# Gate projection, routing order, rank products and last-pair queries of an audio tower, rearranged

## The edit

- The gate's operands change places: the gate weights, padded with zeros to 32 columns, become the stationary operand, and each of the three row tiles gives a 32 x 128 block of the transposed logits, in the bank of the weighted sums beside them (columns 374 to 501), just ahead of the second weighted sums. VectorE copies the 96 x 128 block out, and one transpose brings the logits back with a token on each partition. The largest logit is then read from PSUM.
- The routing moves: gate from step 0 to 3, choice of the expert from step 2 to 5, rank from 4 to 6, placing from 5 to 7, second head transposes from 6 to 7, merge and statistics of the second normalisation from 7 to 8, its reciprocal root from 8 to 9, its rows from 9 to 10, their transposes from 10 to 11 and their copy from 11 to the next step 0; the scatters from 7 and 10 to 8 and 11.
- The rank is made of four products, over 32, 24, 16 and 8 columns, in place of nine over 8 columns each.
- The last pair's queries use two banks in turn as the first pair's do, and start a step later.

```diff
@@ -224,12 +224,13 @@
...
         xn2T = sb("xn2T", [128, PADDED])
-        logits = sb("logits", [128, RT, E])
+        gate_pad = sb("gate_pad", [128, 32])
+        lgT = sb("lgT", [32 * RT, 128])
         top = sb("top", [128, RT, 8])
...
         is_top = sb("is_top", [128, RT, E])
-        chosen = sb("chosen", [128, RT, E], BF16)
+        chosen = sb("chosen", [128, RT + 1, E], BF16)
         place = sb("place", [128, RT, E])
@@ -295,7 +296,13 @@
...
-            return pT1_ps if isinstance(b, int) and b == 0 and j in (1, 3, 5) else b_ps
+            if j not in (1, 3, 5) or not alone(b):
+                return b_ps
+            return pT1_ps if b == 0 else mix_ps
+
+        def alone(b):
+
+            return isinstance(b, int) and b in (0, PAIRS - 1)
...
@@ -552,7 +559,7 @@
...
                               .then_inc(s["x_squared"], 1)
-                    if n == 8 and runs(d):
+                    if n == 9 and runs(d):
                         wait_apart(gp, s["mean2"], d * RT + RT, s["filled"])
@@ -573,7 +580,7 @@
...
                               .then_inc(s["z_added"], 1)
-                    if n == 7 and runs(e):
+                    if n == 8 and runs(e):
@@ -583,7 +590,7 @@
...
                         scatter_rows(0, par)
-                    if n == 10 and runs(e):
+                    if n == 11 and runs(e):
                         for t in range(1, RT):
...
@@ -816,12 +825,12 @@
...
-                wait_apart(dve, s["logits_ok"], e + 1, s["gp_const"])
+                wait_apart(dve, s["lg_tr"], e + 1, s["gp_const"])
                 for t in range(RT):
-                    dve.max(top[:, t, :], logits[:, t, :]).then_inc(s["top_ok"], 1)
+                    dve.max(top[:, t, :], d_ps[:, 32 * t:32 * t + E]).then_inc(s["top_ok"], 1)
                 wait_apart(dve, s["top_ok"], e * RT + RT, s["gp_const"])
                 for t in range(RT):
-                    dve.max_index(top_i[:, t, :], top[:, t, :], logits[:, t, :]).then_inc(s["topi_ok"], 1)
+                    dve.max_index(top_i[:, t, :], top[:, t, :], d_ps[:, 32 * t:32 * t + E]).then_inc(s["topi_ok"], 1)
                 wait(dve, s["topi_ok"], e * RT + RT)
...
@@ -845,7 +854,7 @@
...
                                   ALU.add).then_inc(s["next_ok"], 1)
-                dve.tensor_tensor(place_of[:, :, :], place[:, :, :], chosen[:, :, :], ALU.mult)\
+                dve.tensor_tensor(place_of[:, :, :], place[:, :, :], chosen[:, 0:RT, :], ALU.mult)\
                    .then_inc(s["placeof_ok"], 1)
@@ -894,10 +903,10 @@
...
                            .then_inc(s["max_ok"], 1)
-                    if n == 1 and runs(e):
-                        wait(dve, s["gate_mm"], e + 1)
-                        dve.tensor_copy(logits[:, :, :], d_ps[:, 0:RT * E].rearrange("p (t e) -> p t e", t=RT))\
-                           .then_inc(s["logits_ok"], 1)
+                    if n == 0 and runs(e):
+                        wait(dve, s["xn2_tr"], e + 1)
+                        wait(dve, s["xn2T_stored"], e * 16)
+                        dve.tensor_copy(xn2T[:, :], d_ps[:, 0:PADDED]).then_inc(s["xn2T_ok"], 1)
                     if n == 0 and runs(c):
@@ -905,8 +914,6 @@
...
                         values_copy(c, par)
-                    if n == 2 and runs(e):
-                        choose(e)
                     if n == 3 and runs(b):
@@ -916,36 +923,40 @@
...
                         weighted_copy(1)
+                    if n == 4 and runs(e):
+                        wait(dve, s["gate_mm"], e + 1)
+                        dve.tensor_copy(lgT[:, :], pv_ps[0:32 * RT, COLS:COLS + 128]).then_inc(s["lgT_ok"], 1)
                     if n == 4 and runs(b):
...
                     if n == 5 and runs(e):
+                        choose(e)
+                    if n == 7 and runs(e):
                         place_rows(e, par)
...
                         qx_copy(b, n - 6 + (n > 9), 1 - par)
-                    if n == 7 and runs(d):
+                    if n == 8 and runs(d):
                         merge(d, 1, 1 - par)
-                    if n == 7 and runs(d):
+                    if n == 8 and runs(d):
                         wait(dve, s["h2_ok"], d * 2 + 2)
                         layernorm([h2[1 - par][:, t, :] for t in range(RT)], st2, mv2, "stat2", "mean2", d)
-                    if n == 9 and runs(d):
+                    if n == 9 and runs(b):
+                        qx_copy(b, 4, 1 - par)
+                    if n == 10 and runs(c):
+
+                        wait(dve, s["pv_mm"], c * 2 + 1)
+                        weighted_copy(0)
+                    if n == 10 and runs(d):
                         wait(dve, s["rstd2_ok"], d + 1)
...
                                               rstd2[:, t:t + 1], ALU.subtract, ALU.mult).then_inc(s["xn2_ok"], 1)
-                    if n == 9 and runs(b):
-                        qx_copy(b, 4, 1 - par)
-                    if n == 10 and runs(c):
-
-                        wait(dve, s["pv_mm"], c * 2 + 1)
-                        weighted_copy(0)
-                    if n == 11 and runs(d):
-                        wait(dve, s["xn2_tr"], d + 1)
-                        wait(dve, s["xn2T_stored"], d * 16)
-                        dve.tensor_copy(xn2T[:, :], d_ps[:, 0:PADDED]).then_inc(s["xn2T_ok"], 1)
+                    if isinstance(it, int) and (it, n) == (0, 11):
+                        dve.wait_ge(s["attn_weights"], 48)
+                        dve.tensor_copy(gate_pad[:, 0:E], gate_sb[:, :]).then_inc(s["gate_ready"], 1)
@@ -1043,6 +1054,8 @@
...
                     wait(pe, s["oT_ok"], {3: a * 2 - 5, 7: a * 2 - 4, 11: a * 2 - 4, 15: a * 2 - 3}[u])
+                    if u == 7:
+                        wait(pe, s["lgT_ok"], a - 3)
                 if outer:
@@ -1083,7 +1096,9 @@
...
                 else:
-                    wait(pe, s["qx_ok"], b * 8 + j - (1 if isinstance(b, int) and b == 0 and j < 7 else 0))
+                    wait(pe, s["qx_ok"], b * 8 + j - (1 if alone(b) and j < 7 else 0))
+                    if isinstance(b, int) and b == PAIRS - 1 and j == 1:
+                        pe.wait_ge(s["mix_act"], PAIRS * 16)
                 out = query_bank(b, j)[:, 0:COLS].rearrange("p (b n) -> p b n", b=2)
@@ -1105,8 +1120,9 @@
...
                     wait(pe, s["qx_ok"], c * 8 + 2 * hp + 2)
-                if last_pair(c) and n in (2, 3):
+                if last_pair(c) and n == 2:
                     pe.wait_ge(s["mix_act"], PAIRS * 16)
+                elif last_pair(c) and n == 3:
                     pe.wait_ge(s["xv_ok"], PAIRS)
@@ -1140,6 +1156,27 @@
...
                   .then_inc(s["pT_tr"], 1)
+
+            def gate(e, a):
+
+                wait(pe, s["gate_ready"], 1)
+                wait(pe, s["xn2T_ok"], e + 1)
+                wait(pe, s["oT_ok"], e * 2 + 3 if not isinstance(e, int) or e + 1 < PAIRS else PAIRS * 2)
+                wait(pe, s["lgT_ok"], e)
+                if runs(a):
+                    wait(pe, s["mix_act"], a * 16 + 4)
+                else:
+                    pe.wait_ge(s["mix_act"], PAIRS * 16)
+                for t in range(RT):
+                    g = pe.matmul(pv_ps[32 * t:32 * t + 32, COLS:COLS + 128], gate_pad[:, :],
+                                  xn2T[:, t * 128:t * 128 + 128], start=True, stop=True)
+                g.then_inc(s["gate_mm"], 1)
+
+            def logits_T(e):
+
+                wait(pe, s["lgT_ok"], e + 1)
+                wait(pe, s["attn_ok"], e * 2 + 3 if not isinstance(e, int) or e + 1 < PAIRS else e * 2 + 2)
+                pe.transpose(d_ps[:, 0:32 * RT], lgT[:, :], ident[0:32 * RT, 0:32 * RT]).then_inc(s["lg_tr"], 1)
@@ -1171,16 +1208,11 @@
...
                 wait(pe, s["chosen_ok"], e + 1)
-                wait(pe, s["attn_ok"], e * 2 + 3 if not isinstance(e, int) or e + 1 < PAIRS else e * 2 + 2)
+                pe.matmul(d_ps[:, 0:RT * E + E].rearrange("p (t e) -> p t e", e=E), before[:, :], chosen[:, :, :],
+                          start=True, stop=False)
                 for t in range(RT):
-                    for t2 in range(t):
-                        pe.matmul(d_ps[:, t * E:t * E + E], ones[:, :], chosen[:, t2, :],
-                                  start=(t2 == 0), stop=False)
-                    pe.matmul(d_ps[:, t * E:t * E + E], before[:, :], chosen[:, t, :],
-                              start=(t == 0), stop=True)
-                for t in range(RT):
-                    m = pe.matmul(d_ps[:, RT * E:RT * E + E], ones[:, :], chosen[:, t, :],
-                                  start=(t == 0), stop=(t == RT - 1))
+                    m = pe.matmul(d_ps[:, (t + 1) * E:RT * E + E].rearrange("p (t e) -> p t e", e=E), ones[:, :],
+                                  chosen[:, t:t + 1, :].to_broadcast([128, RT - t, E]), start=False, stop=(t == RT - 1))
                 m.then_inc(s["rank_mm"], 1)
@@ -1236,18 +1268,17 @@
...
                         if runs(e):
```

(36 more changed lines are left out.)

## The program it belongs to

```python
# token mixer: 4 recurrent layers, outputs averaged, frames pooled by 2
for i in range(4):
    X = tanh(X @ W_in[i] + b_in[i])
    z_list.append(tanh((abs(core_diag[i + 1]) * X * X) @ W_out[i] + b_out[i]))
h = pool2(mean(z_list))                          # (64, 187, 128)
# attention over the normalised h, 8 heads: scores = x Q_h x^T
w = softmax(einsum('bnd,hde,bme->bhnm', x, Q, x))
h = h + heads(einsum('bhnm,bmd->bhnd', w, x) @ V_h)
# mixture of 8 experts, top 1, and a shared gelu branch, over the normalised h
logits = xf @ gate_w.T
wts, idx = top_k(logits, 1)                      # its softmax is 1
y = expert_idx(xf) + gelu(xf @ sw1.T) @ sw2.T
out = h + y
```

## Where the time went without the edit

| | |
|---|---|
| median of 3 runs | 1557.29 us |
| profiled execution, its own time | 1557.31 us |
| its span in the profile | 1555.5 us |
| TensorE (PE) matmul busy | 1525.1 us, 98% |
| TensorE weight loads (PEld) busy | 1285.3 us, 83% |
| VectorE (DVE) busy | 1007.5 us, 65% |
| ScalarE (ACT) busy | 929.8 us, 60% |
| GpSimd (POOL) busy | 867.1 us, 56% |
| chain of waits that ended last | PE 96%, DVE 2%, ACT 1% |

### One profiled run, no edit

The page is one execution under the profiler, slowest core; times in us unless marked ns, Lnnn a source line. Parts: engine busy times, 40 slices in busy tenths (PEclk is TensorE's granted clock), DMA queues, the critical chain, the costliest instruction groups (busy, mean ns, idle before and its releaser), DMA issues.

```text
span 1555.5 us, 39837 instructions
## 1 busy us (share of the span) xinstructions
PE 1525.1 (98%) x11469; PEld 1285.3 (83%) x11470; DVE 1007.5 (65%) x2934; ACT 929.8 (60%) x2131; POOL 867.1 (56%) x1079
## 2 busy tenths in 40 slices
PE   6999999999999999999999999999999999999997
PEld 3788888888888888888888888887778799999997
DVE  4567777677767677777677767678420147777775
ACT  4666666666666666666666666665433345555553
POOL 4555666665666665666665666662120026666665
PEclk9999999999999999999999999999999999999999
DMA  3001000011000011000011000001374323333332
GB/s 128 11 21 36 26 26 27 25 38 35 25 25 27 25 38 35 25 25 27 25 38 35 25 25 27 27 29 49 111 215 136 107 59 47 47 48 48 48 46 28
DMA packets 88129, 71.59 MB, mean 46 GB/s; under 512 B 10112, under 2 KB 79744, under 8 KB 87936
## 3 DMA queue, kind: packets, MB, share of 16 engines
q1 hardware_dynamic: 69616, 57.48, 12.9%
q0 software_dynamic: 17872, 13.01, 5.8%
q10 hardware_dynamic: 576, 0.27, 0.1%
HBM read 39.28 MB, written 32.10 MB: 46 GB/s over the span
## 4 chain that ended last, share of the span: by engine, by line
PE 96%; DVE 2%; ACT 1%; issue 0%; DMA 0%; POOL 0%; POOLq 0%; SPq 0%; ACTq 0%; DVEq 0%
PE side_ps L1059 16%; PE score_ps L1120 15%; PE side_ps L1089 7%; PE bank L1307 6%; PE score_ps L1307 6%; PE bank L1211 5%; PE bank L1140 5%; PE bank L1059 5%; PE side_ps L1090 3%; PE bank L1158 3%; PE bank L1319 3%; PE side_ps L1319 3%; PE score_ps L1195 3%; PE side_ps L1195 3%; PE bank L1162 3%; PE bank L1141 2%
## 5 line engine op out<-in xcount | busy, mean ns | idle before, releaser
L526 POOL TENSOR_TENSOR sq<-xl 128x374 f32<-128x374 f32 x240 | 194.1, 809 | 208.3 <-ACT xl L637 207.7
L1120 PE MATMUL score_ps<-xnT,wide 128*128 128x187 f32 x1512 | 305.3, 324 | 0.0
L895 DVE TENSOR_REDUCE neg_max<-score_ps 128x2 f32<-128x374 f32 x378 | 205.1, 543 | 144.7 <-PE score_ps L1120 135.3
L1120 PEld LDWEIGHTS score_ps<-xnT,wide 128*128 128x128 f32 x1512 | 244.3, 188 | 38.8 <-issue 0.6
L808 DVE COPY wide<-side_ps 128x374 f32<-128x374 f32 x253 | 138.3, 547 | 122.7 <-PE side_ps L1090 116.7
L637 ACT ACTIVATE xl<-side_ps,b_in_sb 128x374 f32<-128x374 f32 x248 | 142.0, 573 | 106.1 <-PE side_ps L1059 103.0
L574 POOL TENSOR_TENSOR z_sum<-z_sum,z 128x374 f32<-128x374 f32 x192 | 186.1, 993 | 14.7 <-ACT z L637 14.4
L609 POOL DMA_INDIRECT out_rows<-h_raw,tile_ids x76 | 118.8, 1563 | 78.4 <-DVE h_raw L1027 65.2
L672 ACT ACTIVATE wide<-score_ps,neg_max 128x187 f32<-128x187 f32 x378 | 136.2, 414 | 43.2 <-DVE neg_max L895 43.1
L1059 PE MATMUL side_ps<-xl,w_in_sb 128*128 128x374 f32 x372 | 154.8, 498 | 0.2
L1089 PE MATMUL side_ps<-xnT,q_sb 128*128 128x256 f32 x506 | 151.5, 381 | 1.5 <-DVE wide L808 0.9
(11 more groups left out here) (180 smaller groups left out, 3405.4 us busy)
## 6 DMA issues: line engine op xcount, KB each, us to landing
xin<-in_xT SPq DMA_DIRECT2D x31, 374.0 KB, 3.1
z<-sorted_rows SPq DMA_DIRECT2D x101, 66.0 KB, 1.8
xn2T_store<-xn2T SPq DMA_DIRECT2D x32, 187.0 KB, 2.9
sq<-xn2T_store SPq DMA_DIRECT2D x31, 192.0 KB, 2.4
h_store<-rows SPq DMA_DIRECT2D x32, 128.0 KB
wide<-in_w SPq DMA_DIRECT2D x16, 256.0 KB, 3.8
w_sb<-in_w SPq DMA_DIRECT2D x1, 2048.0 KB, 9.3
h_store<-rows SPq DMA_DIRECT2D x32, 59.0 KB
```

The lines of the kernel that those rows point to most:

```text
L526: gp.tensor_tensor(sq[i][:, h, :], xl[i][:, h, :], xl[i][:, h, :], ALU.mult).then_inc(s["squared"], 1)
L895: dve.tensor_reduce(neg_max[0:score_rows(n), n % 4, :], scores_in(c, n), AX.X, ALU.max, negate=True)\
L1120: v = pe.matmul(out[:, t, :], q, xnT[p][:, half * HALF:half * HALF + TOK], start=True, stop=True)
```

## Expected

TensorE was taken to set the pace, busy all 840 us of the steady stretch; 0.37 us a pair saved, up to 0.1 more from handover, gave 12 us over 32 pairs, end effects cancelling: 1545 us, range 1538 to 1554.

## Timing with the edit

Run time went up by 1.9%.

The kernel after takes 1585.97 us (median of 4 runs, 1585.45 to 1590.07) against 1557.55 us for the kernel before on the same chip: ratio 1.0186, 95% interval 1.0170 to 1.0202. It is 28.4 us slower. Its profiled span is 1583.7 us, 28.2 us longer.

What follows compares the result with a forecast made beforehand.

Steps and rivals of the forecast that it cites:

- A gain of 12 us: Whole kernel: 0.37 us a pair, up to 0.1 more from the gate's handover, over 32 pairs.
- TensorE's saving: TensorE's stream per steady pair: 0.59 + 0.23 leave, 0.23, 0.10 and 0.12 enter, net 0.37 us.
- the gate, in its new form and place: TensorE, steady pair: three gate products of 128 columns, in different column groups, enter at about 0.23 us.
- the transpose of the logits: TensorE, steady pair: a single pass over 96 columns enters, 0.10 us.
- the shorter rank: TensorE, steady pair: nine rank products (0.23 us) leave, four (0.12 us, about half) enter.
- the gate's leaving: TensorE, steady pair: three gate products, each loading 128 columns of weights, leave the stream, 0.59 us.
- handover: TensorE, at the old gate: its slower handover goes too, up to 0.1 us more a pair.
- the one on the other side: Late VectorE work might make TensorE wait 0.5 us a pair more than saved, about 1573 us; given little weight.
- VectorE's placing of the rows: VectorE places just before the second head transposes need it; one of two possible TensorE waits, given little weight.
- its normalised rows: VectorE makes them just before the maximum of step 11; the other possible TensorE wait, given little weight.
- A second query bank for the last pair: End of pair stage, where TensorE idles 2.4 us in 30: should give back about 1 us.
- the closer routing steps: Last iteration: gate, logits, choice and rank in three close steps cost 1 to 2 us, cancelling the second bank.

## Afterwards

### Why the prediction was wrong

**The main cause.** A gain of 12 us was forecast and 28 us were lost. The move of the routing and of the second normalisation by a step put GpSimd's work on top of two instructions of VectorE for which TensorE has to wait. The three row normalisations went from 1.41 to 2.43 us and the pooling from 1.46 to 2.72 us in every second pair, and TensorE waited 0.5 us ahead of the row transposes in every pair and 0.86 us ahead of the pooled transposes in every second one. In the other ones 0.3 us more were lost behind the row transposes, where TensorE's program returns to the start of its loop; that gap was there only with the wait ahead of it. Together this is about 1.1 us a pair. With GpSimd's late additions cut to 8 columns (most of that sum left out) and its scatters issued earlier, both waits vanished, the pair went from 34.3 to 33.2 us and the kernel took 1554.9 us, in place of 1586.0. With GpSimd's scatters alone moved in the kernel before, it took 1573.2 us in place of 1557.1. That is a loss over half as large as the whole, from the position of three scatters on an engine that is busy 56% of the time. There only the pooling is held up (2.39 us), but in every pair; in the kernel after the waits at the normalised rows, gap included, are the larger part (0.68 of the 1.1 us).

**How GpSimd came to be there.** Before, the reciprocal root of the second norm was worked out at step 8 and the late scatters at step 10, ahead of the last additions. After, the root stands behind the squares of step 9 and is followed at once by four additions (3.78 us), and the scatters (2.4 us with their issue) come last. From the root at step 9 to step 1 of the next iteration GpSimd has no pause of over 0.3 us. Issuing the scatters ahead of the additions cured one collision (normalisations 0.89 us) and made the other worse (pooling 3.23 us): 1591.8 us. No order that keeps all the work and avoids both collisions was run, so whether the change can be a gain stays open.

**How an instruction is held up.** Each of the three normalisations takes 0.34 us undisturbed and up to 1.02 us beside additions of 0.98 us, as if each had to let one addition pass. The pooling can lose more: started beside the second of four squares in a row, the first of its two instructions took 2.46 us in place of 0.34 and ended 0.2 us after the last square; the other took 0.34 us. With the scatters issued ahead of the additions the first took 2.96 us, again to 0.2 us behind the last square. The Trainium skill, "SBUF — State Buffer", section "Who interferes with whom", says that a `tensor_scalar` or cast in a 2-port mode takes a port pair that VectorE shares with GpSimd, that whichever issues first has the pair for its whole instruction while the other waits, that an instruction with two SBUF inputs contends with a GpSimd instruction that reads SBUF, and that one with at most one SBUF input outside those modes does not contend. The traces agree: the maxima and the copies out of PSUM keep their 0.54 us beside GpSimd's work, while the normalisations, the pooling (two SBUF inputs) and the cast grow. The pooling let more than one instruction of GpSimd pass, though. Which engine holds the port when is not recorded here, so the mechanism is that page's; that the collision costs the time is measured.

**TensorE's saving: nearly right.** The prediction had the gate, in its new form and place, the transpose of the logits and the shorter rank give back 0.37 us a pair. By the steps, the gate's leaving gave 0.59 and 0.08 of handover, the rank's 0.27; the gate beside the weighted sums cost 0.21, the transpose 0.09, the rank 0.10 and its handovers about 0.2: 0.34 us net. With most of GpSimd's late work out of the way the pair took 33.18 us in place of 33.33, and 0.19 us of wait for a bank was still in it, which makes the same 0.34. The four rank products alone, in their old place, gave 4.0 us.

**What fails beside it: fillers that move away.** The prediction had no term for the second head transposes, 0.33 us of TensorE, which moved from step 6 to step 7. At step 6 they had covered ScalarE's tanh between two mixer products that share a bank; without them TensorE waits 0.19 us. Filling the gap with another group of transposes took this wait away but brought only 0.08 us a pair (1585.1 us in place of 1586.0), for the rank behind it then waited for the choice, itself held up from 0.17 to 0.51 us and from 0.18 to 0.68 us in two small instructions.

**The step that failed** is the one on the other side: "VectorE is idle for over a quarter of the steady stretch, so I give this little weight". The prediction had named VectorE's placing of the rows, for which TensorE did not wait, and its normalised rows, for which it did. The wait for the pooling was in no term. The prediction's price for this side, 0.5 us a pair more than was saved (1573 us), was of the right kind and too small: measured were 1.1 us of collisions, with the loop's gap, and 0.2 us of bank wait against 0.34 saved, which is 0.96 us a pair in the two pairs laid out by steps and 0.99 over the 27. An idle share says nothing about how long an instruction takes at a given place. GpSimd's two moved blocks were in the change and in no term of the sum. And the kernel before already showed the price: its three normalisations took 1.41 us for 0.85, its two poolings 1.46 us for 0.61.

**The end of the pair stage: nearly as forecast.** A second query bank for the last pair was to give back as much as the closer routing steps cost. The last three iterations are 1.9 us longer, 1.3 of it in the first of them, which still has mixer work beside it; the stages behind them are 1.0 us longer, with a wait of 1.61 us for the last choice ahead of the last rank. The start is 1.5 us shorter; why stays open.

### What to carry to other kernels

When work is moved on VectorE or GpSimd, lay the timelines of both side by side over the new places: an instruction that reads SBUF twice, or scales SBUF into SBUF, took three times as long beside GpSimd's additions here, and over eight times beside a run of its squares, and the idle share of either engine does not show it. Look first for instructions of one form with different durations in the profile before (336 and 525 ns here); they mark the collisions that are there already and the schedule's sensitivity. An instruction that is long everywhere does not show that way: the pooling's undisturbed 0.61 us stood only at the end of the stage. A group that is moved on the bounding engine also leaves a hole: ask which latency it covered.

### What was not expected of the hardware

A scatter's issue on GpSimd hardly disturbs VectorE: three normalisations took 0.89 us beside one, 0.85 undisturbed, and the scatter kept its 1.09 us. Additions took them to 2.43 us. Tiny instructions suffer as large ones do: a cast of 128x3 went from 0.17 to 0.52 us beside an addition, and, in the run with another group of transposes moved, a product of 128x24 from 0.18 to 0.68 us beside a square. The pooling does not take turns with squares that follow each other closely: an instruction of 0.34 us took 2.46 us and, with the scatters ahead of the additions, 2.96 us.
